# Seven stages in flight, and transposes of exponentials and states by transfers, in a four-layer graph network

## What was changed

- `att` keeps the projections and the stacking; scores, softmax and output of the attention form a stage `soft`. The norms and the sum behind the attention form `mix`, the graph attention `end`. Seven groups are in flight, and `x3`, `v2s` and the stacked tensor exist twice. The two banks that `att` had in turn go to `att` and `soft`, one each. All orders are new, and SyncE has one of its own, unrolled.
- ScalarE writes the high part of the exponentials from SBUF, VectorE the remainder, and SyncE transposes either part by a transfer: 8 per group. The states' two parts are transposed in the same way after the first and second iteration: 4 per group. The last iteration keeps its TensorE transpose.
- Queries and keys share source and destination tensors, so that 12 stacking transfers of twice the size replace 24.
- The sums of the exponentials come from a column of ones beside the values (33 columns per head) in place of ScalarE's accumulator.
- The output of each layer norm moves from VectorE to ScalarE, with the shift -mean * rstd computed by a new small VectorE operation.

```diff
-LEAD = 6
+LEAD = 8
...
-ALL = ("one", "two", "lin", "att", "end")
-AGE = dict(one=0, two=1, lin=2, att=3, end=4)
+ALL = ("one", "two", "lin", "att", "soft", "mix", "end")
+AGE = dict(one=0, two=1, lin=2, att=3, soft=4, mix=5, end=6)
...
 def att_steps():
...
+    return [("att", "x2T", 0), ("att", "q2T", 0), ("att", "k2T", 0), ("att", "v2", 0)]
+def soft_steps():
+    t = [("base", 0), ("score", 0), ("score", 1), ("probT", 0), ("score", 2), ("probT", 1), ("score", 3),
+         ("head_out", 0), ("probT", 2), ("probT", 3), ("head_out", 1), ("oT", 0), ("proj", 0)]
+    return [("soft",) + s for s in t]
+def mix_steps():
+    return [("mix",) + s for s in (("ln", 2), ("ln_out", 2), ("mix2", 0), ("ln", 3), ("ln_out", 3))]
...
-                ((LIN_TILES, SL, lin_ps), (ATT_TILES, ST, att_ps), (END_TILES, SE, end_ps))
+                ((LIN_TILES, SL, lin_ps), (ATT_TILES, ST[0:1], att_ps), (SOFT_TILES, ST[1:2], soft_ps), (END_TILES, SE, end_ps))
...
+                if step == "nodes" and it + 1 < ITERS:
+                    for part, made, done in ((0, hT_hi, hN_hi), (1, hT_lo, hN_lo)):
+                        wait(sp, made, g, it + 2)
+                        sp.dma_start_transpose(hNs[o][part][:, :, :, :].rearrange("p c b f -> p (c b) f"),
+                                               flat(hTs[o][part])).then_inc(done.of(g), 16)
...
+                if step == "k2T":
+                    i, _, _, s = TILE["score", 2 * GB - 1]
+                    wait_old(sp, s, g, 2, i + 1)
+                    for r, sel, made in ((0, slice(0, 3, 2), k2_hi), (2, slice(1, 3), q2_lo), (1, slice(0, 4, 3), k2_lo)):
...
+                        for j in range(HC):
+                            sp.dma_start(qkst[g.odd][HD * r:HD * (r + 1), :, j, :], qks[HD * j:HD * (j + 1), sel, :])                                .then_inc(stacked.of(g), 16)
+                if step == "probT":
+                    b, half_ = k // 2, k % 2
+                    wait_old(sp, o_f, g, 1, b + 1)
+                    for part, made, done in ((0, exs_hi, pT_hi), (1, exs_lo, pT_lo)):
+                        wait(sp, made, g, k + 1)
+                        sp.dma_start_transpose(pTs[part][:, b % 2, half_ * HC:(half_ + 1) * HC, :],
+                                               exs[part][:, k % 4, :]).then_inc(done[b].sem, 16)
...
-                if step == "nodes":
+                if step == "nodes" and it + 1 == ITERS:
...
-                elif step == "probT":
-                    wait(pe, ex_f, g, k + 1)
-                    for j in range(HC):
-                        r = pe.transpose(t[:, j * N:(j + 1) * N], ex[:, k % 4, j * N:(j + 1) * N], ident[:, :])
...
+                if step == "ln_out":
...
+                    for b in range(GB):
+                        act.activation(dst[:, b, :], src_[:, b, :], ACT.Identity, bias=shift[:, k, b:b + 1],
+                                       scale=rstd[:, k, b:b + 1]).then_inc(ln_sig("ln_out", k)[0].sem, 1)
...
                         r = act.activation(ex[:, k % 4, j * N:(j + 1) * N], sm[:, k % 2, j * N:(j + 1) * N], ACT.Exp,
-                                           bias=nmax[:, k, j:j + 1], accum_out=rsum[:, k, j:j + 1])
+                                           bias=nmax[:, k, j:j + 1])
...
-                    scaled(pTs[0][:, b % 2, half_ * HC:(half_ + 1) * HC, :], cut(t, HC), 1.0).then_inc(pT_hi.sem, 1)
+                    wait(act, ex_f, g, k + 1)
+                    wait_old(act, pT_hi[b], g, 1, 2)
+                    act.activation(exs[0][:, k % 4, :], ex[:, k % 4, :], ACT.Copy).then_inc(exs_hi.sem, 1)
...
-                if step == "nodes" and it + 1 < ITERS:
-                    wait(act, hN_ps, g, it + 1)
-                    act.activation(hNs[o][0][:, :, :], cut(state, GB), ACT.Copy).then_inc(hN_hi.of(g), 1)
...
-                    if it + 1 < ITERS:
-                        wait(dve, hN_hi, g, it + 2)
-                        dve.tensor_tensor(hNs[o][1][:, :, :], cut(state, GB), hNs[o][0][:, :, :], ALU.subtract)\
-                            .then_inc(hN_lo.of(g), 1)
...
-                    src_, dst = norm_of[k]
-                    for b in range(GB):
-                        dve.tensor_scalar(dst[:, b, :], src_[:, b, :], meanvar[:, k, b, 0:1], rstd[:, k, b:b + 1],
-                                          ALU.subtract, ALU.mult).then_inc(ln_sig("ln_out", k)[0].sem, 1)
+                    dve.scalar_tensor_tensor(out=shift[:, k, :], in0=meanvar[:, k, :, 0], scalar=-1.0, in1=rstd[:, k, :],
+                                             op0=ALU.mult, op1=ALU.mult).then_inc(ln_sig("ln_shift", k)[0].sem, 1)
...
-                    low(pTs[1][:, b % 2, hs, :], cut(t, HC), 1.0, pTs[0][:, b % 2, hs, :]).then_inc(pT_lo.sem, 1)
+                    dve.tensor_tensor(exs[1][:, k % 4, :], ex[:, k % 4, :], exs[0][:, k % 4, :], ALU.subtract)\
+                        .then_inc(exs_lo.sem, 1)
```

More of the change, by code:

```diff
@@ L62, in end_steps @@
+def mix_steps():
+    return [("mix",) + s for s in (("ln", 2), ("ln_out", 2), ("mix2", 0), ("ln", 3), ("ln_out", 3))]
 def end_steps():
-    t = [("ln", 2), ("ln_out", 2), ("mix2", 0), ("ln", 3), ("ln_out", 3), ("x3T", 0)]
-    t += [("h3", b) for b in range(GB)]
+    t = [("x3T", 0)] + [("h3", b) for b in range(GB)]
     t += [("edge", 0), ("edge_soft", 0), ("attT", 0), ("out3", 0), ("elu", 0), ("ln", 4), ("ln_out", 4)]
     return [("end",) + s for s in t]
-NO_TILE = ("ln", "ln_out", "mix1", "mix2", "edge_soft", "elu", "base")
+NO_TILE = ("ln", "ln_out", "mix1", "mix2", "edge_soft", "elu", "base", "probT")
@@ L70 @@
 LIN_TILES = [s[1:] for s in lin_steps() if s[1] not in NO_TILE]
 ATT_TILES = [s[1:] for s in att_steps() if s[1] not in NO_TILE]
+SOFT_TILES = [s[1:] for s in soft_steps() if s[1] not in NO_TILE]
 END_TILES = [s[1:] for s in end_steps() if s[1] not in NO_TILE]
 MERGE = {
-    "pe": "tateoaetalllaooletoolettoteeoletealeatlaaeooltaoteattoteaalotaeoalttaoaeae",
-    "act": "laeatolleaeteotoltalotetteoooletelealaaoeltteattaetoolotataaolaaeaatoeoaet",
-    "dve": "altoalealettoleooteteolttoeelatateelatlelaoaolttoeoaaoettataaoaetaletaeoao",
@@ L81 @@
-    "pool": "laoetatotoeoaaaaaetaateelttoelalaleattaelalaooaaetleloteoottetotlteeoltoeo",
-}
-ALL = ("one", "two", "lin", "att", "end")
-AGE = dict(one=0, two=1, lin=2, att=3, end=4)
+    "pe": "blfetteoltbttfoebatlfoobblfbeoooltbafotflbttoaolfttoftlblbbftolboalobttetf",
+    "act": "efbttoltlttfoblobbafotlfbbteoofloabobbtfbtflotoaeltbflfetottblolteotfbaotl",
+    "dve": "ttblfelbbtofetooltbbalfofotfbbltooaoelbttbftobtelftottaflbefolbfoltlabttoo",
+    "pool": "bftlofboteblttbftblotlbtolooaoebfbeotobllbfbttaottfeloffotbaeolftlfbtatotl",
@@ L233, in build @@
         xT_ps, hT0 = sig2("xT_ps", 1), sig2("hT0", 1)
-        hT_hi, hT_lo, hN_hi, hN_lo = (sig2(n, ITERS) for n in ("hT_hi", "hT_lo", "hN_hi", "hN_lo"))
+        hT_hi, hT_lo = (sig2(n, ITERS) for n in ("hT_hi", "hT_lo"))
+        hN0_hi, hN0_lo = sig2("hN0_hi", 1), sig2("hN0_lo", 1)
+        hN_hi, hN_lo = (sig2(n, ITERS - 1, 16) for n in ("hN_hi", "hN_lo"))
         a_ps, a_hi, a_lo = (sig2(n, ITERS) for n in ("a_ps", "a_hi", "a_lo"))
@@ L259, in build @@
                                                     ("q2_hi", "q2_lo", "k2_hi", "k2_lo", "v2_hi", "v2_lo"))
-        stacked = sig("stacked", 6 * HC, 16)
-        sm_f, nmax_f, ex_f, pT_hi, pT_lo = (sig(n, 2 * GB) for n in ("sm_f", "nmax_f", "ex_f", "pT_hi", "pT_lo"))
+        stacked = sig2("stacked", 3 * HC, 16)
+        sm_f, nmax_f, ex_f, exs_hi, exs_lo = (sig(n, 2 * GB) for n in ("sm_f", "nmax_f", "ex_f", "exs_hi", "exs_lo"))
+        pT_hi, pT_lo = ([sig(n + str(b), 2, 16) for b in range(GB)] for n in ("pT_hi", "pT_lo"))
         rinv_f, o_f = sig("rinv_f", GB), sig("o_f", GB)
@@ L308, in gate, with norms @@
             eng.sem_inc(passed.sem, 1)
+        def norms(g):
+            return (y0[g.odd], x1), (y, x2[g.odd]), (proj_o[g.odd], ln_o), (y2, x3[g.odd]), (y_end, y_end)
         stage = {}
@@ L371, in run_all @@
                     body(pair, LEAD + 1, ALL)
-            for n in range(NG, NG + 4):
+            for n in range(NG, NG + AGE["end"]):
                 body(0, n, [s for s in ALL if n - AGE[s] < NG])
@@ L387, in load_x @@
                 wait_old(sp, xT_ps, g, 2, 1)
-                wait_old(sp, hN_lo, g, 2, 1)
+                wait_old(sp, hN0_lo, g, 2, 1)
                 sp.dma_start(x_in[g.odd][:, :, :], x_of(g, x)).then_inc(x_loaded.of(g), 16)
[L391 to L398, removed]
-                    for j in range(HC):
-                        for r, part in enumerate(parts):
-                            d = dst[HD * r:HD * (r + 1), :, :].rearrange("p (c j) t -> p c j t", j=HC)[:, :, j, :]
-                            sp.dma_start(d, src[part][HD * j:HD * (j + 1), :, :]).then_inc(stacked.sem, 16)
@@ new lines, in layers @@
+            def layers(step, k, g):
+                if step == "k2T":
+                    i, _, _, s = TILE["score", 2 * GB - 1]
```

(69 more changed lines are left out.)

118 lines of the change are left out of this document (62 added, 56 removed).

## The computation

```python
x = _layernorm(x + L0(x))      # gated recurrent unit, 3 iterations
x = _layernorm(x + L1(x))      # linear attention, masked by adj, rows divided by their norm
x = _layernorm(x + L2(x))      # 8-head softmax attention masked by adj, projection, o + LN(o)
x = _layernorm(x + L3(x))      # graph attention: leaky relu, softmax, elu
# L0, per iteration
a = adj @ h; av = [a, a]
z = sigmoid(av @ w3.T + h @ u3.T + b); r = sigmoid(av @ w4.T + h @ u3.T + b)
hv = tanh(av @ w5.T + (r * h) @ u5.T + b)
h = (1 - z) * h + z * hv
# L2, per head of 32 columns
attn = softmax(where(adj == 0, -inf, q @ k.T * scale)); o = attn @ v
o = o @ w_proj + b_proj; out = o + LN(o) * gamma + beta
```

## The kernel as it stood

| What | Value |
|---|---|
| median of three runs | 1607.77 us (1607.59 to 1608.94) |
| the profiled execution: own time, span | 1608.28 us, 1606.2 us |
| PE busy | 1413.1 us (88%), 14113 matmuls |
| DVE busy | 1302.1 us (81%) |
| ACT busy | 1028.7 us (64%) |
| POOL busy | 780.7 us (49%) |
| DMA engines' packet time | 12.3% of 16 engines' span |
| ACT reads of the accumulator after the exponentials | 512, mean 194 ns |
| issue of one stacking transfer on SyncE, from issue to landing | 597 ns, 1.9 us (medians) |
| last 156 us of the span (1450 to 1606): PE busy | 84.0 us |

### One profiled run, no edit

One profiled execution on the slowest core, in us unless ns is written; L12 is line 12 of the kernel. 1 busy time (PEld: TensorE's weight loads), 2 busy tenths in 40 slices (PEclk: granted clock), 3 DMA queues, 4 the chain that ended last, 5 costly groups with the idle time before them and its releaser, 6 DMA issues. The chain is left out here.

```text
span 1606.2 us, 39612 instructions
## 1 busy us (share of the span) xinstructions
PE 1413.1 (88%) x14113; PEld 1205.0 (75%) x14113; DVE 1302.1 (81%) x2875; ACT 1028.7 (64%) x2895; POOL 780.7 (49%) x745
## 2 busy tenths in 40 slices
PE   4898999999999999999999999999999999997652
PEld 3787788788878888888788878877888788775431
DVE  4356888889888888898898878988888889888664
ACT  3456776667677766676767756767776667665431
POOL 1343555555545555555455545554555555544212
PEclk9999999999999999999999999999999999999765
DMA  5001011111110111111101111111011111000100
GB/s 156 14 21 28 20 41 41 41 41 37 32 34 20 40 40 40 41 37 32 34 19 40 40 40 40 36 33 34 21 40 40 40 40 36 26 21 21 27 27 13
DMA packets 93044, 57.32 MB, mean 36 GB/s; under 512 B 15600, under 2 KB 91888, under 8 KB 92912
## 3 DMA queue, kind: packets, MB, share of 16 engines
q1 hardware_dynamic: 92912, 55.31, 12.3%
HBM read 21.70 MB, written 8.39 MB: 19 GB/s over the span
## 5 line engine op out<-in xcount | busy, mean ns | idle before, releaser
L480 POOL TENSOR_TENSOR rstd<-meanvar,half 128x2 f32<-128x2 f32 x160 | 122.2, 764 | 270.3 <-DVE meanvar L1019 270.3
L885 ACT ACTIVATE ex<-sm,nmax 128x128 f32<-128x128 f32 x512 | 199.1, 396 | 6.0 <-DVE nmax L1080 4.9
L1078 DVE TENSOR_TENSOR sm<-ST,no_edge 128x512 f32<-128x512 f32 x128 | 87.7, 685 | 40.3 <-PE ST L725 40.3
L729 PE MATMUL ST<-ident,ex 128*128 128x128 f32 x512 | 83.6, 288 | 30.9 <-ACT ex L885 26.7
L885 ACT ACTIVATION_READ_ACCUMULATOR ex<-sm,nmax 128x1 f32 x512 | 99.4, 194 | 0.0
L729 PEld LDWEIGHTS ST<-ident,ex 128*128 128x128 f32 x512 | 57.4, 145 | 48.8 <-DVE sm L1078 28.0
L1080 DVE TENSOR_REDUCE nmax<-sm 128x4 f32<-128x512 f32 x128 | 87.8, 686 | 4.4
L922 DVE SCALAR_TENSOR_TENSOR pTs_lo<-ST,pTs_hi 128x512 f16<-128x512 f32 x128 | 84.9, 682 | 7.3 <-ACT pTs_hi L787 7.3
L469 POOL TENSOR_TENSOR cand_o<-cand_o,hT_o 128x512 f32<-128x512 f32 x48 | 61.1, 1273 | 57.0 <-ACT cand_o L846 57.0
L469 POOL TENSOR_TENSOR cand_e<-cand_e,hT_e 128x512 f32<-128x512 f32 x48 | 61.1, 1273 | 56.2 <-ACT cand_e L846 56.2
L725 PE MATMUL ST<-kst,qst 96*128 96x128 f16 x512 | 52.1, 226 | 40.8 <-DMA kst<-k2s_hi 40.8
(11 more groups left out here) (329 smaller groups left out, 5663.1 us busy)
## 6 DMA issues: line engine op xcount, KB each, us to landing
qst<-q2s_hi SPq DMA_DIRECT2D x256, 32.0 KB, 1.9
kst<-k2s_hi SPq DMA_DIRECT2D x256, 32.0 KB, 1.9
out_x<-y_end SPq DMA_DIRECT2D x32, 256.0 KB, 2.2
x_in_e<-in_x SPq DMA_DIRECT2D x16, 256.0 KB, 3.0
x_keep_e<-in_x SPq DMA_DIRECT2D x16, 256.0 KB, 2.9
x_in_o<-in_x SPq DMA_DIRECT2D x16, 256.0 KB, 2.9
x_keep_o<-in_x SPq DMA_DIRECT2D x16, 256.0 KB, 3.1
qst<-q2s_lo SPq DMA_DIRECT2D x128, 32.0 KB, 1.9
```

Of the source, the lines that this page charges most:

```text
L480: pool.tensor_tensor(rstd[:, k, :], meanvar[:, k, :, 1], half[:, 0:GB], ALU.pow)\
L729: r = pe.transpose(t[:, j * N:(j + 1) * N], ex[:, k % 4, j * N:(j + 1) * N], ident[:, :])
L885: r = act.activation(ex[:, k % 4, j * N:(j + 1) * N], sm[:, k % 2, j * N:(j + 1) * N], ACT.Exp, bias=nmax[:, k, j:j + 1], accum_out=rsum[: ...
L1078: dve.tensor_tensor(smv, cut(t, HC), mb, ALU.add).then_inc(sm_f.sem, 1)
```

## Expected

TensorE was taken to bound the kernel: 5.5 us per group saved, less 1 us of new waits, is 144 us over 32 groups; 1608 - 144 + 15 for filling and draining = 1479, predicted as 1480 us, range 1425 to 1600.

## Measured

Run time went down by 9.4%.

The kernel after takes 1456.47 us (median of four runs, 1455.19 to 1457.35) beside 1607.68 us before: a ratio of 0.906, 95% interval 0.905 to 0.908, 151 us less. Part 1 of the page after: busy us, share of the span, instructions.

A forecast was written before the change was run, and what follows sets the result against it.

The forecast's parts named there:

- a saving of 4.5 us per group of two batches: Whole steady part: 5.5 us of TensorE work and idle time removed, less 1 us of new waits; 144 us over 32 groups.
- TensorE bounds the steady part: Steady part before: TensorE, busy 374.2 of 400 us, works 43 of a group's 46 us and sets its time.
- 24 transposes, 2.8 us per group: TensorE: removing 16 transposes of exponentials and 8 of states, at 0.47 us per four, saves 2.8 us per group.
- the terms 2.8, 1.0, 0.5 and 1.3: TensorE per group: transposes 2.8 us; idle before exponentials' transposes 1.0, states' 0.5, scores 1.3; stated together as 5.5.
- 1.0 for new waits: TensorE: 1 us per group charged against the saving for new waits on transfers.
- The stacking gets a stage boundary, which removes the 1.3 us wait: Before the scores: a boundary between making and using stacked queries and keys should remove 1.3 us idle per group.
- VectorE at 34 us, ScalarE near 31: Per group after: VectorE falls from 40 to about 34 us and does not bind; ScalarE, 31.5 before, stays near 31.
- called tiny: VectorE: the change adds five tiny operations per group, with no separate size given, inside the about 34 us.
- the sum (40 - 5.5 - 1.4 to 34): VectorE per group: 40 us less norm outputs (3.3 plus 2.2) and two state remainders (1.4), plus five operations: about 34.
- the priced risk: SyncE or DMA: 12 transposing transfers over 3.2 us each exceed 46 us; at 4 us, about 1970 us; slower 0.16.
- the forecast's limit was 3.2 us: SyncE's queue or DMA engines: above this per transposing transfer, 12 plus 9 us of other work exceed a 46 us group.
- Two more stages of filling and draining: Start and end of the pipeline: two added stages cost some 15 us in total.

## Looking back

### Why the time was right and the reason wrong

The forecast was 1480 us with a range of 1425 to 1600, and a saving of 4.5 us per group of two batches; 1456.5 us and 5.1 us per turn (one group's worth of work) were measured. The argument behind it did not hold.

**The main cause.** The kernel before stood at several limits at once, and the 151 us came from moving them together; the change that none of the gain survives without is the halved number of stacking transfers. With 24 of them put back in place of 12, the new kernel took 1629 us and not 1456, slower than the old one by 23 us. Other parts put back alone in the new kernel cost less: the states transposed on TensorE 76 us, the norms' outputs on VectorE 67 us, 24 transposes added on TensorE 31 us. These costs do not add up, since each one alone makes another engine or queue the limit, and the new orders fit the new steps. In the old kernel a turn ran in a row through the attention stage: SyncE issued 24 transfers for 17 us, and 28 us of scores, softmax, output and the next projections followed, with VectorE busy 25.9 and TensorE 26.3 us of them. There twelve transfers for 24 took 37 us off, 3.9 us less of VectorE's softmax work per group 37 us, 2.1 us less of TensorE's 4 us, and all three 90 us. These cuts stand in for the change and are not its parts: the change takes 3.1 us of VectorE's work, not 3.9. The rest of the 151 us was not taken apart, and no run has the seven stages and their orders without the other edits.

**"TensorE bounds the steady part", since it is busy 374 of 400 us: this step failed.** A share of 93.5% was taken for the limit. Leaving out 18 transposes per group in the old kernel, 2.1 us of its 43, gave 0.1 us per turn; its busy time fell, and its idle time took up the difference. In the new kernel 24 transposes put back cost 1.0 of their 2.8 us per turn, after TensorE had risen to 98.4% busy.

**24 transposes, 2.8 us per group: rightly priced, wrongly credited.** The cost of four, 0.47 us, was read correctly. By itself it gives little back, as the last paragraph says; it matters because TensorE would otherwise be the next limit: its 43.0 us of work per turn before are more than the whole turn of 40.9 us after, and with 24 transposes added to the new kernel the turn is 42.0 us. That the total came out close is in part luck. TensorE's work plus its idle time is the length of a turn whichever engine sets it, so a sum over TensorE looks right either way: its work fell by 3.7 us where 2.8 were forecast, and its idle time by 1.4 where 1.7 were (the terms 2.8, 1.0, 0.5 and 1.3 add up to 5.6 and not 5.5, less 1.0 for new waits). What the work fell by beyond the transposes was not taken apart.

**"The stacking gets a stage boundary, which removes the 1.3 us wait": the size was right, the reason wrong.** The wait went, and it was worth what it showed: twelve transfers for 24 in the old kernel, with no new boundary, removed it and gave 1.2 us per turn. The boundary alone does not remove it: with 24 transfers in the new kernel TensorE waits 4.0 us per turn for the stacked tensor, since the new order still puts the scores right behind the stacking. With twelve, the last is issued at 830.1 us, lands some 2.0 us later, and the scores follow at 835.1 us, so 3 us were to spare; 24 take 7 us more. What the boundary does is let the next group's queries be made before the softmax and output are done, 16.9 us after the scores where it was 27.2. What that gives in time, no run shows. The long wait also lets the granted clock fall to 0.51 for 5 us, which is the lower of its two levels, 1.2 GHz, and TensorE's work per turn grew from 39.3 to 40.9 us by it. The Trainium skill, "TensorE: Matmul & The Clock Gate", Part 1, describes those two states and names TensorE's recent activity as what selects them; by this trace that agrees.

**VectorE at 34 us, ScalarE near 31: too low.** Measured were 37.0 and 33.3 us per turn. Five operations on 128x2 values were called tiny; they took 710 ns on average, 3.6 us per group, where the sum (40 - 5.5 - 1.4 to 34) had left 0.9 us for them. ScalarE's outputs of the norms took 0.595 us each, where VectorE's had taken about 0.41 us for the usual ones. So VectorE stayed at 91% of the steady part, and the norms' return to it cost 67 us.

**The transposing transfers were the priced risk, and did not bite.** One holds SyncE 1.21 to 1.27 us and lands after 2.5 us; the forecast's limit was 3.2 us. But the right question was order, not load: with 24 stacking transfers in the new kernel SyncE issues for about 31 us of a turn (12 x 1.25 + 24 x 0.6 + about 1.4 us), well under 41, and still that kernel was slower than the old one, because the scores stand behind the last of the transfers. The Trainium skill, "DMA: Bandwidth & Descriptors", section "Issuing engines are not separate DMA queues", calls the time to issue a transfer usually small relative to the transfer. Here it is not: one issue takes 0.60 us beside 2.0 us from issue to landing, and a row of twelve takes 8.1 us.

**Two more stages of filling and draining: 15 us forecast, 10 us measured.**

### What to carry to other kernels

In a software pipeline with fixed orders, follow one step of a stage round to the same step of the next group, across all queues, and add the stretches; a busy share near 90% on three engines does not name the limit. The short wait at the end of a chain of transfers tells what the chain costs now, not what it will cost once the other work beside it shrinks: 1.2 us per turn in the old kernel, 4.0 us in the new one with the same 24 transfers. Before crediting an engine with the turn, leave some of its work out, or add some, and see how much of it comes back. Count a transfer by what it holds the issuing queue and by what stands behind it there, not by its bytes: merging two transfers into one of twice the size took a row of issues from 15.1 to 8.1 us.

### What was not expected of the hardware

- The issue of a small transfer between SBUF tensors took 0.60 us on SyncE for 32 KB and for 64 KB alike, and landing 1.9 and 2.0 us. A transposing one of 128x512 float16 values took 1.21 to 1.27 us (medians of its lines) and 2.5 us.
- The operation on 128x2 values took 116 ns at the least and 1,233 ns at the most (median 882). The slow ones start while GpSimd works and end with it; one of them in VectorE's and GpSimd's timelines of the kernel after:

```profile
625.28 1.23 DVE L1053 SCALAR_TENSOR_TENSOR shift<-meanvar,rstd 128x2 f32<-128x2 f32 x1
```

```profile
625.15 1.34 POOL L508 TENSOR_TENSOR base_e<-x_e,lnbeta_b 128x512 f32<-128x512 f32 x1
```

They end at 626.51 and 626.49 us. Of the 97 such operations between 300 and 1100 us, 78 took over 0.2 us, and every one of them began during a GpSimd operation and ended within 0.03 us of its end. The Trainium skill, "SBUF — State Buffer", section "SBUF: two separate sides", says that VectorE and GpSimd share one pair of ports, and that a VectorE operation with two SBUF inputs and a GpSimd operation that reads SBUF hold it against each other, each for its whole instruction. The 78 agree with it; no run here took GpSimd's operations away to show it. The other 19 do not fit it: they took 0.15 us each while a GpSimd operation on 128x2 values (`rstd` from `norm`, 0.7 us) ran, as far as the rough spans of GpSimd show, from before their start to past their end.
